# Output projection fused into grouped attention, with the query and output weights held on chip as high and low halves

## The diff under test

`project_out` is no longer called for this layer; `at` is gone. Both weight matrices are loaded whole and split in `grouped_kv`, each through one buffer of half a matrix, so that the second half is loaded when GpSimd has made the low part of the first. In `grouped_attention` the units now go batch by batch, the loop is written out, ScalarE takes the high half of a unit's result straight from PSUM, VectorE the low half, and TensorE multiplies both by the output weights of the head, adding up over the heads of a batch in two PSUM banks. Score banks go from four to two, probability buffers from four to five. The values are read where they lie, without the copy per group of heads.

```diff
+        wq = st.sb("wq", [P, wq_d.shape[1]])
+        HALF = wq_d.shape[1] // P // 2
+        wo = st.sb("wo", [P, HALF, D])
+        wo_hi_ready, wo_lo_ready = st.sem("wo_hi_ready"), st.sem("wo_lo_ready")
...
+        def wq_half(c):
+            return wq_d[c * P:(c + 1) * P, :]
+        def wo_half(k):
+            return wo_d.rearrange("(k h p) n -> k p h n", p=P, k=2)[k]
         def load(sp):
             for i, d in enumerate((wk_d, wv_d)):
                 sp.dma_start(w[i][:, :, :], d.rearrange("(c p) n -> p c n", p=P)).then_inc(w_in[i], 16)
             sp.dma_start(mem.rope[:, :, :], rope_d.rearrange("a p n -> p a n")).then_inc(rope_in, 16)
+            sp.dma_start(wq[:, :], wq_half(0)).then_inc(wq_in, 16)
+            sp.dma_start(wo[:, :, :], wo_half(0)).then_inc(wo_in, 16)
         normalise(core, core.x, "ln", 1e-5, rms_eps=1e-5, weight_dram=norm1_d, ahead=load)
         block = st.block()
+        @block.sync
+        def _(sp):
+            sp.wait_ge(wq_ready, 1)
+            sp.dma_start(wq[:, :], wq_half(1)).then_inc(wq_in, 16)
+            sp.wait_ge(wo_lo_ready, 1)
+            sp.dma_start(wo[:, :, :], wo_half(1)).then_inc(wo_in, 16)
...
                 nc.scalar.activation(hi[i][:, :, :], w[i][:, :, :], ACT.Identity).then_inc(hi_ready, 1)
+            for c in range(DC):
+                act.wait_ge(wq_in, 16 * (c + 1))
+                nc.scalar.activation(mem.wq_hi[:, c, :], wq[:, :], ACT.Identity).then_inc(wq_hi_ready, 1)
+            act.wait_ge(wo_in, 16)
+            nc.scalar.activation(mem.wo_hi[:, 0:HALF, :], wo[:, :, :], ACT.Identity).then_inc(wo_hi_ready, 1)
...
+            act.wait_ge(wo_in, 32)
+            nc.scalar.activation(mem.wo_hi[:, HALF:2 * HALF, :], wo[:, :, :], ACT.Identity).then_inc(wo_hi_ready, 1)
...
+            for c in range(DC):
+                pool.wait_ge(wq_hi_ready, c + 1)
+                nc.gpsimd.tensor_tensor(mem.wq_lo[:, c, :], wq[:, :], mem.wq_hi[:, c, :].bitcast(F32),
+                                        ALU.subtract).then_inc(wq_ready, 1)
+            pool.wait_ge(wq_ready, DC)
+            for k in range(2):
+                half = slice(HALF * k, HALF * (k + 1))
+                pool.wait_ge(wo_hi_ready, k + 1)
+                nc.gpsimd.tensor_tensor(mem.wo_lo[:, half, :], wo[:, :, :], mem.wo_hi[:, half, :].bitcast(F32),
+                                        ALU.subtract).then_inc(wo_lo_ready, 1)
...
-    SDEEP = 4
-    QB, AB, SB, TB = 0, 1, 2, 6
-    LAG, OUT = 3, 8
+    UNITS = BATCH * HEADS
+    TILES = UNITS * TPB
+    SDEEP, PDEEP, QDEEP = 2, 5, 2
+    QB, AB, SB, TB, OB = 0, 1, 2, 4, 6
+    LAG, PV, SAVED, OUT = 3, 8, 11, 13
...
-            def split(h):
-                dve.wait_ge(w_hi_ready, h + 1)
-                nc.vector.tensor_tensor(w_lo[:, :, :], raw, w_hi[:, :, :].bitcast(F32), ALU.subtract).then_inc(w_ready, 1)
...
+            def rotation(n):
+                m, i = n // TPB, n % TPB
+                if i >= 2:
+                    m, part = m + 2, i - 2
+                else:
+                    m, part = m + 1, i + 2
+                if 2 <= m < UNITS:
+                    rotate(m, part)
...
+            def save_output(n):
+                m = n // TPB
+                if n % TPB == 0:
+                    dve.wait_ge(a_hi_ready, m + 1)
+                    nc.vector.tensor_tensor(a_lo[:, m % 2, :], ps[:, AB, :], a_hi[:, m % 2, :].bitcast(F32),
+                                            ALU.subtract).then_inc(a_saved, 1)
+            def collect(n):
+                m, i = n // TPB, n % TPB
+                if m % HEADS == HEADS - 1 and i % 2:
+                    dve.wait_ge(out_done, n + 1)
+                    t = TPB * (m // HEADS) + i - 1
+                    nc.vector.tensor_tensor(acc[:, t:t + 2, :], acc[:, t:t + 2, :],
+                                            ps[:, OB + i // 2, :].rearrange("p (t n) -> p t n", t=2),
+                                            ALU.add).then_inc(out_saved, 1)
+            for m in range(2):
+                for part in range(3):
+                    rotate(m, part)
+                settle(dve)
+                rotate(m, 3)
+            steps((LAG + 1, save), (0, maximum), (1, shares), (SAVED, save_output), (0, rotation), (OUT + 1, collect))
...
+            def save_output(n):
+                m = n // TPB
+                if n % TPB == 0:
+                    act.wait_ge(a_done, n + TPB)
+                    if m >= 2:
+                        act.wait_ge(out_done, TPB * (m - 1))
+                    nc.scalar.activation(a_hi[:, m % 2, :], ps[:, AB, :], ACT.Identity).then_inc(a_hi_ready, 1)
+            steps((LAG, save), (0, exponent), (SAVED, save_output))
...
+            def projection(n):
+                m = n // TPB + 2
+                if n % TPB == 1 and m < UNITS:
+                    project(m)
+            def score(n):
+                m, i = n // TPB, n % TPB
+                b, g, bank = m // HEADS, m % HEADS // REP, SB + n % SDEEP
                 if i == 0:
+                    pe.wait_ge(q_ready, m + 1)
+                if n >= SDEEP:
+                    pe.wait_ge(p_ready, n - SDEEP + 1)
+                T.matmul(ps[:, bank, 0:keys(n)], qt[:, m % QDEEP, i * P:(i + 1) * P],
+                         mem.kt[:, g, b * SEQ:b * SEQ + keys(n)], start=True, stop=False, skip_group_check=True)
...
+            def product(n):
+                m, j = n // TPB, n % TPB
+                b, g = m // HEADS, m % HEADS // REP
                 if j == 0:
+                    pe.wait_ge(pt_ready, n + TPB)
+                    if m:
+                        pe.wait_ge(a_saved, m)
                 t, cols = TPB * b + j, slice(j * P, SEQ)
+                dims = slice(g * P, (g + 1) * P)
+                mm3(nc, ps[:, AB, cols], (mem.v_hi[:, t, dims], mem.v_lo[:, t, dims]),
+                    (pt_hi[:, m % 2, j, cols], pt_lo[:, m % 2, j, cols]),
                     start=j == 0, stop=j == TPB - 1).then_inc(a_done, 1)
...
+            def products(n):
                 if n % TPB < TPB - 1:
+                    product(n)
                 if n % TPB == TPB - 2:
+                    product(n + 1)
+            def output(n):
+                m, i = n // TPB, n % TPB
+                h = m % HEADS
+                if i == 0:
+                    pe.wait_ge(a_saved, m + 1)
+                if h == 0 and m and i % 2 == 0:
+                    pe.wait_ge(out_saved, i // 2 + 1)
+                rows = slice(i * P, (i + 1) * P)
+                mm3(nc, ps[:, OB + i // 2, (i % 2) * D:(i % 2 + 1) * D], (a_hi[:, m % 2, rows], a_lo[:, m % 2, rows]),
+                    (mem.wo_hi[:, h, :], mem.wo_lo[:, h, :]), start=h == 0 and i % 2 == 0,
+                    stop=h == HEADS - 1).then_inc(out_done, 1)
+            for m in range(2):
+                project(m)
+            steps((0, score), (LAG, transpose), (0, projection), (OUT, output), (PV, products))
...
-        mem.at = st.sb("at", [P, wq_d.shape[1] // P, TOK])
         with Stage(core) as kv:
             mem.rope = kv.sb("rope", [P, 2, SEQ])
             mem.kt = kv.sb("kt", [P, KV, TOK])
             mem.v_hi = kv.sb("v_hi", [P, NT, KV * P], F32R)
             mem.v_lo = kv.sb("v_lo", [P, NT, KV * P], F32R)
             mem.causal = core.causal
-            mem.wo = OutWeights(kv, wo_d, mem.rope[:, :, :].rearrange("p a n -> p (a n)"))
-            grouped_kv(core, mem, norm1_d, wk_d, wv_d, rope_d)
-            grouped_attention(core, mem, wq_d)
-            project_out(core, mem.at, mem.wo, core.u)
+            mem.wq_hi = kv.sb("wq_hi", [P, DC, wq_d.shape[1]], F32R)
+            mem.wq_lo = kv.sb("wq_lo", [P, DC, wq_d.shape[1]], F32R)
+            mem.wo_hi = kv.sb("wo_hi", [P, wq_d.shape[1] // P, D], F32R)
+            mem.wo_lo = kv.sb("wo_lo", [P, wq_d.shape[1] // P, D], F32R)
+            grouped_kv(core, mem, norm1_d, wq_d, wk_d, wv_d, wo_d, rope_d)
+            grouped_attention(core, mem, core.u)
```

More of the change, by code:

```diff
@@ L695, in rope_product, with grouped_kv @@
     return nc.vector.tensor_tensor(crossed[H:P, :], src[0:H, :], sin[0:H, :], ALU.mult)
-def grouped_kv(core, mem, norm1_d, wk_d, wv_d, rope_d):
+def grouped_kv(core, mem, norm1_d, wq_d, wk_d, wv_d, wo_d, rope_d):
     nc, ps = core.nc, core.ps
@@ L777, in _, with grouped_attention @@
                 last.then_inc(v_done, 1)
-def grouped_attention(core, mem, wq_d):
+def grouped_attention(core, mem, acc):
     nc, ps = core.nc, core.ps
-    HEADS = wq_d.shape[1] // P
+    HEADS = mem.wo_hi.shape[1]
     REP = HEADS // mem.kt.shape[1]
-    TILES = BATCH * TPB
-    SDEEP = 4
-    QB, AB, SB, TB = 0, 1, 2, 6
-    LAG, OUT = 3, 8
+    UNITS = BATCH * HEADS
[3 more added lines that the diff above has]
+    LAG, PV, SAVED, OUT = 3, 8, 11, 13
     with Stage(core) as st:
[L796 to L800, removed]
+        qt = st.sb("qt", [P, QDEEP, SEQ])
         straight = st.sb("straight", [P, SEQ])
         crossed = st.sb("crossed", [P, SEQ])
[L803 to L812, removed]
```

(184 more changed lines are left out.)

33 lines of the change are left out of this document (1 added, 32 removed).

## The program it belongs to

```python
def attention(x, wq, wk, wv, wo):
    b, s, _ = x.shape
    q = (x @ wq).reshape(b, s, H, HD)
    k = (x @ wk).reshape(b, s, KV, HD)
    v = (x @ wv).reshape(b, s, KV, HD)
    cos, sin = rope_cos_sin(s)
    q = apply_rope(q, cos, sin)
    k = apply_rope(k, cos, sin)
    ...
    scores = jnp.einsum('bqhd,bkhd->bhqk', q, k) / np.sqrt(HD)
    ...
    scores = jnp.where(causal[None, None], scores, jnp.finfo(scores.dtype).min)
    probs = jax.nn.softmax(scores, axis=-1)
    out = jnp.einsum('bhqk,bkhd->bqhd', probs, v).reshape(b, s, H * HD)
    return out @ wo
```

## Where the time went without the edit

| stretch | us | PE busy | DVE busy | ACT busy | POOL busy |
|---|---|---|---|---|---|
| whole span | 2467.1 | 1983.7 | 1533.8 | 1206.2 | 678.1 |
| first F, keys and values, 90 to 128 | 38 | 29.20 | 25.15 | 5.20 | 10.31 |
| first F, attention, 250 to 372 | 122 | 112.10 | 109.76 | 70.48 | 44.38 |
| first F, output projection, 380 to 440 | 60 | 52.69 | 23.92 | 21.10 | 20.30 |
| second F, attention, 890 to 1150 | 260 | 233.31 | 224.17 | 143.65 | 91.06 |

### One profiled run, no edit

The page is one execution under the profiler, slowest core; times in us unless marked ns, Lnnn a source line. Parts: engine busy times, 40 slices in busy tenths (PEclk is TensorE's granted clock), DMA queues, the critical chain, the costliest instruction groups (busy, mean ns, idle before and its releaser), DMA issues. The chain is left out here.

```text
span 2467.1 us, 42508 instructions
## 1 busy us (share of the span) xinstructions
PE 1983.7 (80%) x12013; PEld 1627.6 (66%) x12013; DVE 1533.8 (62%) x4152; ACT 1206.2 (49%) x3384; POOL 678.1 (27%) x943
## 2 busy tenths in 40 slices
PE   2689998598388679998789599999998648898976
PEld 1566666498277656666579478878886337777763
DVE  6688984412478578886521466556654447777873
ACT  1145554221178325555312277777773136776751
POOL 0133334132045123333223100000003104554531
PEclk6799999799599689999989799999999779999998
DMA  0000001597111000001199300000000011111101
GB/s 25 30 26 26 26 22 34 170 329 245 48 28 34 26 26 26 26 26 35 35 311 331 105 14 14 13 13 13 21 1 26 24 48 44 35 28 43 35 1 41
DMA packets 128250, 148.11 MB, mean 60 GB/s; under 512 B 15046, under 2 KB 91372, under 8 KB 128108
## 3 DMA queue, kind: packets, MB, share of 16 engines
q1 hardware_dynamic: 121516, 132.30, 17.4%
q0 software_dynamic: 4416, 12.06, 1.3%
q10 hardware_dynamic: 2176, 2.10, 0.3%
HBM read 108.93 MB, written 11.27 MB: 49 GB/s over the span
## 5 line engine op out<-in xcount | busy, mean ns | idle before, releaser
L1918 POOL TENSOR_TENSOR prob<-prob,share 128x256 f32<-128x256 f32 (+3 forms) x384 | 253.9, 666 | 281.0 <-DVE share L2053 276.2
L889 POOL TENSOR_TENSOR prob<-prob,share 128x128 f32<-128x128 f32 (+3 forms) x256 | 184.3, 720 | 356.2 <-DVE share L934 355.8
L2061 DVE TENSOR_TENSOR pt_lo<-ps,pt_hi 128x256 fp32r<-128x256 f32 (+3 forms) x384 | 173.9, 453 | 65.4 <-ACT pt_hi L1976 56.0
L1965 ACT ACTIVATE prob<-ps,shift 128x256 f32<-128x256 f32 (+3 forms) x384 | 192.0, 500 | 44.9 <-DVE shift L2046 38.3
L1976 ACT ACTIVATE pt_hi<-ps 128x256 fp32r<-128x256 f32 (+3 forms) x384 | 157.8, 411 | 97.9 <-PE ps L2140 95.4
L991 ACT ACTIVATE pt_hi<-ps 128x128 fp32r<-128x128 f32 (+3 forms) x256 | 112.6, 440 | 188.8 <-PE ps L1046 188.7
L2140 PE MATMUL ps<-ident,prob 128*128 128x128 f32 x864 | 164.5, 282 | 39.2 <-DVE pt_lo L2061 28.9
L2046 DVE TENSOR_REDUCE shift<-ps 128x1 f32<-128x256 f32 (+3 forms) x384 | 172.4, 449 | 32.1 <-PE ps L2130 31.8
L1035 PE MATMUL ps<-kt,qt 128*128 (+4 forms) x512 | 182.5, 439 | 0.0
L1584 PE MATMUL ps<-xt,up 128*128 128x128 f32 x1472 | 175.8, 279 | 0.0
L1584 PEld LDWEIGHTS ps<-xt,up 128*128 128x128 f32 x1472 | 172.3, 196 | 0.1
(11 more groups left out here) (445 smaller groups left out, 5660.3 us busy)
## 6 DMA issues: line engine op xcount, KB each, us to landing
up<-in_L_ffn_w SPq DMA_DIRECT2D x92, 512.0 KB, 6.5
dn<-in_L_ffn_w SPq DMA_DIRECT2D x46, 512.0 KB, 5.2
queries_in<-u SPq DMA_DIRECT2D x96, 128.0 KB, 2.3
keys_in<-u SPq DMA_DIRECT2D x80, 64.0 KB, 2.0
at<-in_L_ffn_wq SPq DMA_DIRECT2D x32, 128.0 KB, 2.3
vg_hi<-v_hi SPq DMA_DIRECT2D x16, 256.0 KB, 2.7
vg_lo<-v_lo SPq DMA_DIRECT2D x16, 256.0 KB, 2.9
given<-rows SPq DMA_DIRECT2D x4, 1024.0 KB
```

Source lines behind the costliest of these rows:

```text
L889: nc.gpsimd.tensor_tensor(prob[:, d, 0:keys(n)], prob[:, d, 0:keys(n)], share[:, d, :].to_broadcast([P, keys(n)]), ALU.mult).then_inc(p_no ...
L1918: nc.gpsimd.tensor_tensor(prob[:, d, 0:keys], prob[:, d, 0:keys], share[:, d, :].to_broadcast([P, keys]), ALU.mult).then_inc(p_normed, 1)
L1965: nc.scalar.activation(prob[:, n % PDEEP, 0:keys], ps[:, SB + n % SDEEP, 0:keys], ACT.Exp, bias=shift[:, n % SDEEP, :], accum_out=total[:, ...
L2061: V.tensor_tensor(pt_lo[here], ps[:, TB + n % 2, 0:keys].rearrange("p (k q) -> p k q", q=P), pt_hi[here].bitcast(F32), ALU.subtract).then_ ...
```

## A guess before measuring

The prediction took attention to be paced by a ring between engines, which the change lengthens. Per layer 93 + 27 - 57 = +63 us, twice +126 us, gave 2595 us, between 2535 and 2650, with 0.88 for slower.

## Timing with the edit

Slower: a run takes 3.8% more time than it did.

The change makes the kernel slower: 2561.58 us (median of four runs, 2561.04 to 2566.20) against 2469.46 us for the kernel before on the same chip. The ratio is 1.0381, with a 95% interval of 1.0360 to 1.0403. The profiled execution has a span of 2559.9 us against 2467.1.

The account below looks back on a forecast made before the run.

Parts of the forecast that it names:

- this ring: Attention: TensorE waits until a unit's result has left its bank; the change lengthens this, with both halves after the 512-key exponential.
- All three terms of the forecast: Per layer: +93 us for attention's units, +27 us for the later start, -57 us for the removed projection stage.
- The term for the unit: Attention: each unit grows by about 2.9 us to 10.8, times 32 is +93 us a layer.
- the restart of TensorE: Attention, after the wait for the bank: at 302.69 before, it would come near 304.9, so 2.2 us later.
- Half of the output matmuls in the wait: Attention: twelve 256-column output matmuls cost 1.44 us a unit, of which half fits into TensorE's wait.
- The price of 0.12 us each: Attention: cost of each of the twelve 256-column output matmuls, 1.44 us a unit.
- The term for the start: Ahead of attention: serial weight splitting after the last key sum, +30 us, less 3 for query weights already there, +27 us.
- The projection stage: After attention: the separate output projection is removed, which saves 57 us a layer.
- The case for faster: Attention: low half's wait hides behind other TensorE work, unit 8.5 us, layer gains 11 us, ending at 2446 us; chance 0.08.

## Looking back

### Why the prediction was right in direction and too high in size

The forecast was 2595 us, slower by 126 us; the kernel took 2561.6 us against 2469.5, slower by 92 us. A unit below is one head of one batch, and each of the two F layers has 32.

**The main cause** is the order of the steps on ScalarE. TensorE may write a unit's product with the values into the one PSUM bank only when the high and the low half of the last unit have left it. In the changed kernel ScalarE takes the high half behind the exponential of 512 keys, so scores, maximum, exponential, high half and low half run one after another while TensorE waits 1.57 us a unit (0.50 and 0.73 by turns before). With only ScalarE's order changed, so that the high half comes first, the same instructions took 2484.9 us instead of 2561.6: 77 us of the 92 are gone. The reverse edit bears it out: the kernel before, with nothing changed but its store moved behind that exponential, took 2612.3 us instead of 2467.8. The forecast named this ring, and the trace shows each of its links.

**The second cause** is the serial splitting of the weights ahead of attention, through buffers of half a matrix. Attention starts 21 to 22 us later in each of the two layers. With one GpSimd subtraction moved ahead of the key sums the kernel took 2545.5 us, 16 less; with both orders changed it took 2458.2 us, 0.38% under the kernel before (ratio 0.9949 to 0.9974). The two edits together give back the whole loss: attention in the first F still starts 11.8 us later with them than before, but from there to the added result it takes 15.9 us less.

All three terms of the forecast were too large, and two of the errors were partly covered by the third. For a layer it had 93 us for the units, 27 for the start and 57 for the projection taken out, 63 in sum; the first F measured 78.2, 21.3 and 51.9, or 47.6.

**The term for the unit was too high.** The forecast had it grow by 2.9 us, to 10.8; it grew by 2.6, to 10.47. The step that failed is the restart of TensorE, which was to come 2.2 us later. It was read off the old timeline by adding the exponential, its read and the low half to it. Counted from the start of the last product with the values, the old restart came after 2.78 us in the unit that the forecast read (299.91 to 302.69), the new one after 4.14 (307.08 to 311.22): 1.36 us more. In the old order four transposes stood between that product and the 512-key scores; TensorE's timeline of the kernel before has them:

```profile
299.91 0.28 PE L38 MATMUL ps<-pt_lo,vg_hi 128*128 128x128 f32 x1
300.02 0.62 PE L1046 MATMUL ps<-ident,prob 128*128 128x128 f32 x4
300.48 1.02 PE L1035 MATMUL ps<-kt,qt 128*128 x2
```

The changed kernel makes these transposes ahead of the products, so its scores follow 0.11 us behind the product instead of 0.57, and the maximum 1.17 us behind the scores instead of 1.44 (301.92 less 300.48). These two, 0.46 and 0.27 us, are most of what the restart came earlier than forecast.

That unit also had the longer of the two waits that alternate in the kernel before. On the mean of both kinds the old restart came after 2.67 us, so the new one is 1.47 us later, and the way from the restart to the last product takes 6.33 us instead of 5.22, or 1.11 more. The sum, 2.58 us, is the growth that was measured. Two groups of output matmuls stand on that way and take 0.78 of the 1.11 us (304.17 to 304.52 and 306.12 to 306.55), and seven transposes stand there instead of five; the remaining 0.33 us is not taken apart further. Times 32, 2.6 us would be 83 us a layer. The last units of a layer grew by less, so that from the first score to the last unit's stored result the first F takes 334.9 us instead of 256.7, which is 78.2 more.

**Half of the output matmuls in the wait** was right: the other half takes 0.78 us where the forecast had 0.72. The price of 0.12 us each held within a group; a group whose first weight load is late takes 0.43 instead of 0.35. With eight of the twelve left out, a unit at full clock fell by 0.49 us, not by the 1.0 us of their sum.

**The term for the start was too high**, 27 us for 21 to 22. A GpSimd subtraction of 2048 columns took 4.5 us and not four times 1.27; the second loads took 4.8 and 5.4 us where 5.5 was set; the ScalarE copies took 1.9 us each instead of 2.1; and the first score came 6.9 us after the last subtraction (143.06 to 149.99), where it had come 11.3 us after the values (117.4 to 128.7), so that 4.4 us were saved there and not 3.

**The projection stage** taken out was put at 57 us, too much. The forecast counted from 382.4 us, the end of the store before the last; from the end of the last store (385.42) the old stage took 54.4 us until its result had been added. In the changed kernel 2.5 us still follow the last unit's low half, so 51.9 us went. By luck this error set itself against the other two: 78.2 - 51.9 gives the 26.3 us by which the stretch from the first score to the added result grew in the first F.

**The case for faster**, that the low half hides behind TensorE's other work, did not come about in this order of steps. It nearly does with ScalarE's order changed: the wait was 0.21 us, the unit 9.09 us against the 8.5 that the forecast gave it for that case. The way from the restart to the last product stays at 6.33 us there. Of the remaining 0.6 us this study takes no further account.

### What to carry to other kernels

When a buffer with one copy is handed around between engines, write down every instruction that stands, in each engine's own order, between the last write and the release; what is merely ahead of the release in a queue counts as much as what it needs. In this kernel a release belonged ahead of work that had to wait for something newer, but with it first on ScalarE and VectorE the kernel took 2504.8 us and with it first on ScalarE alone 2484.9, as on VectorE it delayed the engine's own next hand-over. Large operands that are split through buffers of half their size make a chain of load, copy and subtraction; look for what else stands behind its waits in the engines' orders.

### What was not expected of the hardware

A wait of about 2 us that came back in each unit went with a lower granted clock of TensorE in some of the units, and these units cost more than the wait. In the steady part of attention the granted clock was 1.00 with 0.50 and 0.73 us of wait in 7.88 us (before) and with 1.57 in 10.47 (the changed kernel). With the old kernel's store moved behind the exponential the wait was 2.0 to 2.1 us: one unit in three took 9.1 to 9.2 us at a clock of 1.00, and the others 10.7 to 10.9 at 0.84. With eight of twelve output matmuls left out and a wait of 2.04 us, about one unit in four took 11.1 to 11.3 us at 0.85 and the others 9.98 at 1.00, and the saving of 0.49 us a unit shrank to 9 us in all. Matmuls of 512 columns start 0.43 us apart where the clock is at the lower level instead of 0.23, near the ratio of the two levels, 1.2 and 2.4 GHz. In both kernels TensorE had a longer wait and, for its length, less work in a unit than in the changed kernel; which of the two brought the clock down no run separates.

The Trainium skill, in "TensorE: Matmul & The Clock Gate", Part 1, says that the throttled level is the default and that activity lifts it. The trace of the changed kernel agrees: after TensorE had stood for 16.89 us in the middle of the values, its granted clock was 0.50 from 124.94 to 129.80 us, while it worked without a break, and 1.00 from 130.11 to 133 us.
